# Layer 1's attention in steps of two tiles, and one-hot selects over all 128 rows

**Profiler page.** One profiled execution on the slowest core, in us unless ns is written; L12 is line 12 of the kernel. 1 busy time (PEld: TensorE's weight loads), 2 busy tenths in 40 slices (PEclk: granted clock), 3 DMA queues, 4 the chain that ended last, 5 costly groups with the idle time before them and its releaser, 6 DMA issues. The chain is left out here.

```text
span 1839.1 us, 28187 instructions
## 1 busy us (share of the span) xinstructions
PE 1684.2 (92%) x8926; PEld 1318.7 (72%) x8926; DVE 1057.1 (57%) x2342; ACT 801.9 (44%) x1784; POOL 654.2 (36%) x642
## 2 busy tenths in 40 slices
PE   4979999967999957999999999999999999999876
PEld 3845555455777735788888888888888888888765
DVE  3576777476555573545555645555646555455583
ACT  3137777743222232544434534534444444344433
POOL 3023212143333322534433533532543534444352
PEclk9979999988999978999999999999999999999988
DMA  3631111022112022000000000000000010000011
GB/s 116 143 58 43 31 27 20 2 87 81 41 46 76 0 66 79 7 24 30 23 6 29 23 6 29 23 6 29 23 21 14 23 34 6 23 11 12 1 47 46
DMA packets 64143, 64.66 MB, mean 35 GB/s; under 512 B 6739, under 2 KB 43345, under 8 KB 64060
## 3 DMA queue, kind: packets, MB, share of 16 engines
q1 hardware_dynamic: 64078, 63.85, 12.9%
HBM read 51.71 MB, written 11.69 MB: 34 GB/s over the span
## 5 line engine op out<-in xcount | busy, mean ns | idle before, releaser
L1191 POOL TENSOR_TENSOR a_probs<-a_probs,a_rinv 128x128 f32<-128x128 f32 (+7 forms) x256 | 285.6, 1147 | 597.4 <-DVE a_rinv L1383 597.4
L1400 DVE TENSOR_TENSOR a_pt_l<-bank,a_pt_h 128x256 fp32r<-128x256 f32 (+1 forms) x448 | 220.0, 499 | 387.0 <-ACT a_pt_h L1302 381.0
L1302 ACT ACTIVATE a_pt_h<-bank 128x256 fp32r<-128x256 f32 (+1 forms) x448 | 199.1, 445 | 537.2 <-PE bank L1540 535.9
L1344 DVE CUSTOM_DVE_ANT_0 a_probs<-slot,mask 128x1024 f32<-128x1024 f32 (+7 forms) x256 | 192.0, 753 | 57.4 <-PE slot L392 53.9
L1540 PE MATMUL bank<-ident,a_probs 128*128 128x128 f32 x1152 | 204.4, 278 | 16.1 <-DVE a_pt_l L1400 8.9
L841 DVE CUSTOM_DVE_ANT_0 a_junk<-slot,mask 128x128 f32<-128x128 f32 (+7 forms) x256 | 181.1, 752 | 57.8 <-PE slot L863 56.3
L1265 ACT ACTIVATE a_probs<-a_probs,a_low 128x1024 f32<-128x1024 f32 (+7 forms) x256 | 197.8, 777 | 19.2 <-DVE a_low L1344 15.9
L825 ACT ACTIVATE a_pt<-bank 128x512 f32<-128x512 f32 (+3 forms) x384 | 161.3, 499 | 55.5 <-PE bank L890 53.0
L1540 PEld LDWEIGHTS bank<-ident,a_probs 128*128 128x128 f32 x1152 | 142.4, 141 | 56.3 <-DVE a_pt_l L1400 23.4
L392 PE MATMUL bank<-a_pt_h,a_vh 128*128 128x256 f32 (+1 forms) x448 | 177.9, 397 | 0.0
L392 PE MATMUL slot<-a_kh,a_qh 128*128 128x512 f32 (+3 forms) x384 | 133.8, 348 | 12.8 <-DVE a_vt L1356 5.5
(11 more groups left out here) (313 smaller groups left out, 3658.5 us busy)
## 6 DMA issues: line engine op xcount, KB each, us to landing
wq_raw<-in_L_attn_w_q SPq DMA_DIRECT2D x32, 256.0 KB, 6.3
a_wo_raw<-in_L_attn_w_o SPq DMA_DIRECT2D x32, 256.0 KB
f_raw<-in_L_ffn_qweight_gu SPq DMA_DIRECT2D x80, 64.0 KB, 2.2
a_q_stack<-q_parts SPq DMA_DIRECT2D x30, 128.0 KB
f_raw<-in_L_ffn_qweight_down SPq DMA_DIRECT2D x10, 256.0 KB, 3.1
q_first<-q_parts SPq DMA_DIRECT2D x18, 128.0 KB, 4.5
acc<-in_L_attn_resid SPq DMA_DIRECT2D x2, 1024.0 KB
q_parts<-p_rh SPq DMA_DIRECT2D x8, 256.0 KB, 3.8
```

The costliest lines, as they stand in the source:

```text
L1191: pool.tensor_tensor(block_of(u, b), block_of(u, b), rinv[:, u % NB, b:b + 1].to_broadcast([P, width(u, b)]), ALU.mult).then_inc(norm_done, 1)
L1302: act.activation(pt_h[:, n % 4, c:HALF], tbank[n % 2][:, c:HALF], ACT.Copy).then_inc(pt_hi, 1)
L1344: dve.tensor_tensor_reduce(block_of(u, b), slot_of(n)[:, 0:w], mask[:, T - w:T], 1.0, 3e38, ALU.add, ALU.min, low[:, i, b:b + 1]).then_inc ...
L1400: dve.tensor_tensor(pt_l[:, n % 4, c:HALF], tbank[n % 2][:, c:HALF], pt_h[:, n % 4, c:HALF].bitcast(F32), ALU.subtract).then_inc(pt_lo, 1)
```

**Starting point.**

| what | value |
|---|---|
| time, median of 3 (range) | 1843.81 us (1839.67 to 1844.76) |
| the profiled execution: its time, its span | 1840.78 us, 1839.1 us |
| TensorE busy over the span | 1684.2 us (92%) |
| VectorE, ScalarE, GpSimd busy | 1057.1, 801.9, 654.2 us |
| stretch 330 to 560 us: TensorE busy, granted clock | 202.19 us, 0.93 |
| stretch 560 to 700 us: TensorE busy, granted clock | 111.39 us, 0.87 |
| stretch 780 to 1680 us: TensorE busy, granted clock | 878.52 us, 1.00 |
| stretch 1000 to 1400 us: TensorE busy | 196.75 + 194.03 us of 400 us |
| the same stretch: weight loads of the transposes waiting for a subtraction | 7.6 us, 15 times, longest 1.2 us |
| ScalarE's copy of K's high part, 128x1024 | 1.02 us |
| VectorE's low part of an output, 128x512 | 0.68 us |

**Computes.**

```python
# layer 0, feed-forward: 4-bit weights, a scale and a zero for each group of rows
w_gu = sc[g_idx] * (wq - (zq[g_idx] + 1))            # 512 x 2752, 4 groups
gate, up = split(x @ w_gu)                           # INTER = 1376
x = x + layernorm((silu(gate) * up) @ w_d)           # w_d: 1376 x 512, 10 groups
# layer 1, attention: 32 query heads, 8 key/value heads, width 128, one batch of 1024
q, k, v = h @ w_q, h @ w_k, h @ w_v
probs = softmax(causal(q @ k.T * 128 ** -0.5))
x = x + layernorm((probs @ v) @ w_o)
```

**Patch.** In layer 1's attention a step is a pair of tiles. On TensorE: the pair's items, both tiles' transposes, then both products with V. On ScalarE: the high parts of K, Q, V, the two copies, then the exponentials. On VectorE: all items, then the two subtractions. The items' places are set anew. In the SwiGLU stage (and the stage ahead of it, which makes the first tile's weights) the selects run over all 128 rows, with the rows that are not used set to zero, the zero part of the down projection's one-hots gets a tile of its own (one more ScalarE copy for each tile), and the bias product of the last stage runs over 128 rows instead of 33.

```diff
     def scores_at(u):
-        if not one:
-            return ((0, 2, 4, 6), (0, 1, 3, 4))[u % 2]
         if u in (UNITS // 2, UNITS):
-            return 0, 1, 2, 3
+            return 0, 0, 1, 1
         if u == UNITS - 3:
             return 0, 0, 1, 1
-        return ((1, 3, 5, 6), (0, 1, 3, 5))[u % 2]
+        return ((1, 2, 3, 3), (0, 1, 2, 2))[u % 2]
...
     def steps(u, has_next):
         v = u + AHEAD
-        out = [[] for _ in range(KBS[u % 2])]
+        out = [[] for _ in range(KBS[u % 2] // 2)]
         if v < UNITS or has_next:
             for b, t in zip((3, 2, 1, 0), scores_at(u)):
                 out[t].append(("S", v, b))
+        if u == UNITS - 2 and has_next:
+            out[0].append(("VT", 0))
+        if u in (UNITS // 2, UNITS):
+            for c, t in enumerate((2, 2, 3, 3)):
+                out[t].append(("W", (4 if u == UNITS else 0) + c))
+        if u == UNITS - 3 and has_next:
+            out[1].append(("K", GH))
         j = (u + 3) // 2
-        if one and u % 2 and (j < GH or has_next):
-            out[3 if u == UNITS - 3 else 2].append(("Q", j))
...
+        if u % 2 and (j < GH or has_next):
+            out[2 if u == UNITS - 3 else 1].append(("Q", j))
+        if u == UNITS:
             out[0].append(("V", 0))
-            out[3].append(("V", 1))
...
+            out[1].append(("V", 1))
...
                 # VectorE
                 def unit(g, place, has_next, u, his):
-                    for kb, its in enumerate(steps(u, has_next)):
+                    for pair, its in enumerate(steps(u, has_next)):
                         for it in its:
-                            if it[0] == "S":
-                                item(g, place, it, g * HIS + his)
-                        n, c = first_tile[u] + kb, tile_col(u, kb)
-                        dve.wait_ge(pt_hi, g * TURN + (n + 1))
-                        dve.tensor_tensor(pt_l[:, n % 4, c:HALF], tbank[n % 2][:, c:HALF],
-                                          pt_h[:, n % 4, c:HALF].bitcast(F32), ALU.subtract).then_inc(pt_lo, 1)
-                        if one and kb == LAG - 1 and u:
+                            item(g, place, it, g * HIS + his)
+                            his += it[0] in ("K", "Q", "V")
+                        if pair == 1 and u:
                             low_out(g, u - 1)
+                        for kb in (2 * pair, 2 * pair + 1):
+                            n, c = first_tile[u] + kb, tile_col(u, kb)
+                            dve.wait_ge(pt_hi, g * TURN + (n + 1))
+                            dve.tensor_tensor(pt_l[:, n % 4, c:HALF], tbank[n % 2][:, c:HALF],
+                                              pt_h[:, n % 4, c:HALF].bitcast(F32), ALU.subtract).then_inc(pt_lo, 1)
...
                 # TensorE
                 def unit(g, place, has_next, u):
-                    for kb, its in enumerate(steps(u, has_next)):
+                    for pair, its in enumerate(steps(u, has_next)):
                         for it in its:
                             item(g, place, it)
-                        n, c = first_tile[u] + kb, tile_col(u, kb)
...
-                        t.then_inc(turned, 1)
-                        if kb >= LAG:
-                            times_v(g, place, u, kb - LAG)
-                        elif u:
-                            times_v(g, place, u - 1, KBS[(u - 1) % 2] + kb - LAG)
+                        for kb in (2 * pair, 2 * pair + 1):
+                            n, c = first_tile[u] + kb, tile_col(u, kb)
+                            if kb == 0:
+                                pe.wait_ge(norm_done, g * (4 * UNITS) + 4 * (u + 1))
+                            pe.wait_ge(pt_lo, g * TURN + (n + 1))
+                            for b in range(c // P, 4):
+                                t = pe.transpose(tbank[n % 2][:, b * P:(b + 1) * P],
+                                                 block_of(u, b)[:, kb * P:(kb + 1) * P], ident[:, :])
+                            t.then_inc(turned, 1)
+                        for kb in (2 * pair, 2 * pair + 1):
+                            if kb >= LAG:
+                                times_v(g, place, u, kb - LAG)
+                            elif u:
+                                times_v(g, place, u - 1, KBS[(u - 1) % 2] + kb - LAG)
...
     # SwiGLU stage, select
-                            pe.matmul(zo, zero_gu[0:64 + GD, (2 * c + i) * P:(2 * c + i + 1) * P], sel_gu[0:64 + GD, :, cols], start=True, stop=True)
-                            mm = pe.matmul(so, hot[0:32 + GD, :], sel_gu[0:32 + GD, :, cols], start=True, stop=True)
+                            pe.matmul(zo, zero_gu[:, rows], sel_gu[:, :, cols], start=True, stop=True)
+                            mm = pe.matmul(so, hot_gu[:, rows], sel_gu[:, :, cols], start=True, stop=True)
...
-        bias_parts, one_h = sb("bias_parts", [33, D], F32R), sb("one_h", [33, P], F32R)
+        bias_parts, one_h = sb("bias_parts", [P, D], F32R), sb("one_h", [P, P], F32R)
```

More of the change, by code:

```diff
@@ L924, in scores_at @@
     def scores_at(u):
-        if not one:
-            return ((0, 2, 4, 6), (0, 1, 3, 4))[u % 2]
         if u in (UNITS // 2, UNITS):
-            return 0, 1, 2, 3
+            return 0, 0, 1, 1
         if u == UNITS - 3:
             return 0, 0, 1, 1
-        return ((1, 3, 5, 6), (0, 1, 3, 5))[u % 2]
-    INVERT_AT = (0, 0) if one else (2, 1)
+        return ((1, 2, 3, 3), (0, 1, 2, 2))[u % 2]
     NORM_AHEAD = 1
-    LONG = ("K", "Q", "W", "VT")
     def steps(u, has_next):
         v = u + AHEAD
-        out = [[] for _ in range(KBS[u % 2])]
+        out = [[] for _ in range(KBS[u % 2] // 2)]
         if v < UNITS or has_next:
@@ L944, in steps @@
                 out[t].append(("S", v, b))
-        j = (u + 3) // 2
-        if one and u % 2 and (j < GH or has_next):
-            out[3 if u == UNITS - 3 else 2].append(("Q", j))
[L948 to L952, removed]
-            out[0].append(("V", 0))
-            out[3].append(("V", 1))
[L955 to L962, removed]
+        if u == UNITS - 2 and has_next:
[5 more added lines that the diff above has]
+            out[1].append(("K", GH))
+        j = (u + 3) // 2
+        if u % 2 and (j < GH or has_next):
+            out[2 if u == UNITS - 3 else 1].append(("Q", j))
+        if u == UNITS:
+            out[0].append(("V", 0))
+            out[1].append(("V", 1))
         return out
@@ L973, in schedule @@
     def schedule(has_next):
-        return [it for u in units_of(has_next) for tile in steps(u, has_next) for it in tile] + tail(has_next)
+        return [it for u in units_of(has_next) for pair in steps(u, has_next) for it in pair] + tail(has_next)
     start = [("K", 0), ("VT", 0), ("Q", 0), ("V", 0), ("V", 1), ("Q", 1)] if one else []
@@ L978, in attention @@
     first = list(start)
-    start += [it for u in range(2) for tile in steps(u, True) for it in tile]
+    start += [it for u in range(2) for pair in steps(u, True) for it in pair]
     N0, N = len(start), len(schedule(True))
@@ L1292, in unit @@
                 def unit(g, place, has_next, u):
-                    late = []
-                    for kb, its in enumerate(steps(u, has_next)):
-                        if any(it[0] in LONG for it in its):
-                            for it in late:
+                    for pair, its in enumerate(steps(u, has_next)):
+                        for it in its:
+                            if it[0] in ("K", "Q", "V"):
                                 item(g, place, it)
-                            late = []
-                        n, c = first_tile[u] + kb, tile_col(u, kb)
-                        act.wait_ge(turned, g * TURN + (n + 1))
-                        act.wait_ge(pv_done, g * TURN + (n + 1))
-                        act.activation(pt_h[:, n % 4, c:HALF], tbank[n % 2][:, c:HALF], ACT.Copy).then_inc(pt_hi, 1)
-                        if one and kb == LAG - 1 and u:
-                            high_out(g, place, u - 1)
[L1305 to L1309, removed]
+                        if pair == 1 and u:
+                            high_out(g, place, u - 1)
+                        for kb in (2 * pair, 2 * pair + 1):
+                            n, c = first_tile[u] + kb, tile_col(u, kb)
+                            act.wait_ge(turned, g * TURN + (n + 1))
+                            act.wait_ge(pv_done, g * TURN + (n + 1))
+                            act.activation(pt_h[:, n % 4, c:HALF], tbank[n % 2][:, c:HALF], ACT.Copy).then_inc(pt_hi, 1)
+                        for it in its:
+                            if it[0] == "S":
+                                item(g, place, it)
                 def turn(g, place, has_next):
@@ L1392, in unit @@
                 def unit(g, place, has_next, u, his):
-                    for kb, its in enumerate(steps(u, has_next)):
+                    for pair, its in enumerate(steps(u, has_next)):
                         for it in its:
```

(50 more changed lines are left out.)

**Outcome.** New time over old: 0.9967, so close to no change.

The changed kernel takes 1837.73 us (median of 11 runs, 1834.03 to 1841.84), the kernel before 1844.04 us (11 runs, 1839.67 to 1847.31): a ratio of 0.9967, 95% interval 0.9956 to 0.9978. That is 6.3 us, where 17 us were forecast.

A forecast was written before the change was run, and what follows sets the result against it. TensorE was taken to bound both changed stages. Changes saved 19 us and selects 10, waits added 33 less 15 already there: -11 us, then shaded to a likeliest 1827 us, range 1804 to 1850.

The forecast's parts named there:

- TensorE sets the end in both stages: Attention and SwiGLU: TensorE, busy 390.8 of 400 us from 1000 to 1400 us, sets the pace, so the end follows it.
- 224 fewer changes from transposes to products save 19 us: Attention: the first product with V behind transposes lasts 85 ns longer; 448 such changes become 224, about 19 us less.
- selects over 128 rows save 10 us: SwiGLU stage: extras of about 1.1 us in each of 11 tiles should go; with some idle time, 10 us.
- waits on VectorE and ScalarE cost 33 us, 18 net of those there before: Attention: 16 us at Q items, 9 at the second V item, 8 at score and K items; 15 off for existing waits.
- 21 us were put down: Attention: TensorE's waits already there, some 9 us in 400 or 21 over the stage; 15 taken off as partly the same.
- the worst case: Attention: Q, V and W items hold both banks 3 us more each turn, TensorE waits 24 us more, 1853 us; slower 0.16.
- the sum: Whole kernel: -19 - 10 + 33 - 15 = -11 us.
- the likeliest case: Whole kernel: 1827 us, put somewhat lower than the sum; range 1804 to 1850 us.
- the shading: Whole kernel: likeliest time set somewhat below the sum, since VectorE-TensorE slack was taken tightly in every step; 1827 us.

**Why the prediction was wrong in its size.**

The change made the kernel 6.3 us faster, 1844.04 to 1837.73 us. The cause is the selects over 128 rows: with them alone the kernel took 1830.62 us, 12.9 us less than the kernel before it in the same comparison. The pairs of tiles in attention cost: with them alone it took 1850.16 us, 6.6 us more. The direction was forecast rightly; the gain of 17 us was nearly three times too large. That the direction came out is in part luck: for attention the forecast had 19 us saved and 18 lost, a gain of 1 us, where it lost 6.6, and the selects happened to give more than that.

- **That TensorE sets the end in both stages.** This held. What TensorE started earlier in the SwiGLU stage (14.0 us in the traces) arrived at attention as 13.3 us, and a longer turn of attention arrived at the end.
- **That 224 fewer changes from transposes to products save 19 us.** This is the step that failed: the saving is nil within what the runs can tell. The prediction took 85 ns from the duration of the first product behind a block of transposes (364 ns against 279). The starts show that this product begins 0.08 us too early by the pace of the transposes (0.11 us each; 0.36 us for four, 0.79 for eight), and so only lasts that much longer: the 85 ns are time moved from one record to its neighbour. With all other engines in the new order and TensorE alone alternating as before, so that the 28 changes of a turn are back, the kernel took 1837.70 us against 1837.73 and a turn 131.3 us against 131.4, where 11 to 19 us more were expected if they cost anything.
- **That selects over 128 rows save 10 us.** The mechanism held, the size was too small: 12.9 us. The prediction held the 0.31 us behind a select against the 0.23 us of a matmul with 512 columns; a select has 256, and over 128 rows it takes 0.12. Four selects fell from 1.15 to 0.49 us, or to 0.82 where the matmul behind them then waits 0.33 us for VectorE's addition. The down projection's two, with 512 columns over 10 and 42 rows, were not counted at their own price: they fell from 0.42 to 0.23 us each.
- **That waits on VectorE and ScalarE cost 33 us, 18 net of those there before.** Net they cost 6.6 us. The parts that were counted came out close: 0.66 us behind Q items against 0.65, 1.01 us at the second V item against 1.1. But what was already there was read too small: 4.6 us in a turn of 130.4 us, 37 us in 8 turns, where 21 us were put down, and 0.70 us at a V item and 0.69 at a score item in the unit of K were among it. And one wait was not seen at all: 1.43 us in each turn ahead of the first W of each half, since ScalarE copies the output's high part behind two exponentials of 1.15 and 1.04 us (in one of the two units behind V's high part as well). With this copy moved ahead of them in one unit the kernel took 1829.04 us, 8.7 us less than the changed kernel. With the output's parts behind the subtractions in the units that hold Q, it took 1827.46 us.
- **That in the worst case 24 us more of waits end at 1853 us.** The figure doesn't add up: 24 us on top of the sum (1833 us) make 1857, and on top of the likeliest case (1827 us) 1851. Such waits did not come: those of over 0.15 us rose by 1.4 us in a turn.
- **That the likeliest case lies 6 us under the sum.** Nothing in the rows bore that; the sum was 11 us, and the shading moved it away from what was measured.

So the attention part has no gain to set against its waits: per turn those of over 0.15 us rose from 4.6 to 6.0 us, and the turn, with all gaps, from 130.42 to 131.38 us. How the waits that vanished (2.0 us in a turn, mostly at subtractions and at the slot of V's projection) split among the moves of single items was not run.

**What to carry to other kernels.**

When a record looks longer behind another kind of instruction, add up starts over the whole block, neighbours included, before calling it a cost: a pipelined engine's durations can hand time to each other. Price a matmul over part of the rows against a full one of the same number of columns, and by the spacing of its own kind in the trace. When items are gathered in front of a step, follow the queue of each engine that feeds the step, ScalarE's as well as VectorE's; moving the consumer alone ahead, with its producer left behind, turned a wait of 1.0 us into one of 3.4.

**What the runs showed of the hardware.**

- Selects over 42 and 74 rows, alternating, came 0.31 us apart (the second of a group 0.22 behind the first); the same over 128 rows came 0.12 us apart, and the loads of their weights took the same time in both: 183 and 187 ns over 42 and 74 rows, 188 ns over 128. The Trainium skill says so of the loads (TensorE: Matmul & The Clock Gate, "LDWEIGHTS (loading the stationary operand)"): their time goes by the columns and not by the rows. The trace agrees, so the loss lies in how the matmuls follow each other. Before, the load of a select starts together with its own matmul:

```profile
579.60 0.18 PEld L2100 LDWEIGHTS bank<-f_sel_gu,f_hot_gu 42*128 42x128 f32 x1 [0.24 <-issue]
579.60 0.38 PE L2100 MATMUL bank<-f_sel_gu,f_hot_gu 42*128 x1
```

After, loads come 0.12 us apart like the matmuls and ahead of them:

```profile
579.13 0.19 PEld L2091 LDWEIGHTS bank<-f_sel_gu,f_hot_gu 128*128 128x128 f32 x1
579.25 0.19 PEld L2090 LDWEIGHTS bank<-f_sel_gu,f_zero_gu 128*128 128x128 f32 x1
579.37 0.19 PEld L2091 LDWEIGHTS bank<-f_sel_gu,f_hot_gu 128*128 128x128 f32 x1
```

- Fewer rows alone did not make the loss. In the last tile of the same stage of the kernel before, matmuls of 512 columns over 96 rows followed each other after 0.23 us, as over 128 rows; over 10, 42 and 33 rows (the selects of the down projection, the bias product) the next start came after 0.42 to 0.43 us. Whether the number of rows or the change of it from one matmul to the next makes this was not run. Over 96 rows, before:

```profile
654.03 0.40 PE L392 MATMUL slot<-f_dl,f_hh 96*128 96x512 f32 x1
654.27 0.40 PE L392 MATMUL slot<-f_dh,f_hl 96*128 96x512 f32 x1
```

- With the output's high and low parts moved ahead of the score items in the two units of a turn that hold W, the kernel took 1872.78 us, 35 us more than the changed kernel. TensorE had one wait of 3.2 us in a turn, as the timeline marks it, and behind the one at 995 us stood 6 us at a granted clock of 0.50, that is 1.2 GHz instead of 2.4; full matmuls there came 0.43 us apart instead of 0.23. The waits of up to 1.0 us that the changed kernel has in the same unit left its clock at 1.00. So a reordering that adds one long wait costs more than the wait. With that order most turns took 136.3 to 136.4 us against 131.4, 5.0 us more, of which the longer wait at the V item makes 2.4; two turns with a shorter slow stretch behind the same wait took 134.9 and 135.2 us.
